# The softmax chain of a group moved ahead of the next step's work in two edge passes of a graph network

### What does this kernel compute?

```python
# second layer (attention): grouped by origin
scores = jnp.einsum('ehd,ehd->eh', q[origin], k[dest]) * scale * edge_weights
e = jnp.exp(scores - segment_max(scores, origin)[origin])
attn = e / (segment_sum(e, origin)[origin] + 1e-16)
vals = segment_sum(attn[..., None] * v[dest], origin)
...
# third layer (GATv2): grouped by dst, self loops added
e = leaky_relu(xl[src] + xr[dst], 0.2)
score = jnp.einsum('ehc,hc->eh', e, att)
alpha = jnp.exp(score - segment_max(score, dst)[dst])
alpha = alpha / segment_sum(alpha, dst)[dst]
out = segment_sum(alpha[:, :, None] * xl[src], dst) + bias
```

### Which lines change?

Inside the four `step` functions of `soft_pass` the same instructions stand in another order. VectorE, in the first step after a group, begins with the scans of the maxima, then takes the edge terms, the links, the messages and the subtraction of the maxima, and only then compares the places and adds to the accumulator. TensorE sends the links back right after it has made them, and turns the weights, ahead of the next step's expansion; ScalarE takes the exponentials and writes out the weights ahead of the next step's two copies. The message part that ScalarE hands on comes behind those copies, but for the step of the weights.

```diff
--- before.py
+++ after.py
@@ -1200,9 +1200,6 @@
                         until(act, diff_ready, q)
                         act.activation(score[:].rearrange("p n e -> p (n e)"), ps[:, 3, 0:score.shape[1] * P], ACT.Copy
                                        ).then_inc(score_kept, 1)
-                    if has(k, 1):
-                        lower(k + 1, i + 1)
-                        select(k + 1, (i + 1) % RING)
                     if i % SLOTS == 1 and has(k, -SLOTS - 1):
 
                         act.wait_ge(weights_turned, q + 1)
@@ -1210,7 +1207,6 @@
                         act.activation(shares[:, par].rearrange("p t (a h) -> p t a h", h=H), share_ps, ACT.Copy)
                         act.activation(fades[:, par, :], fades_ps, ACT.Copy).then_inc(weights_ready, 1)
                         act.wait_ge(weights_ready, q + 1)
-                    if has(k, -LAG):
                         hand(k - LAG, (i - LAG) % RING)
                     if i % SLOTS == 0 and has(k, -SLOTS):
 
@@ -1221,6 +1217,11 @@
                         act.wait_ge(weighed, 2 * q + 1)
                         act.activation(fade[:, 0:1], decay[:, 1:2], ACT.Identity, bias=minus[0:H, 0:1]
                                        ).then_inc(weighed, 1)
+                    if has(k, 1):
+                        lower(k + 1, i + 1)
+                        select(k + 1, (i + 1) % RING)
+                    if i % SLOTS != 1 and has(k, -LAG):
+                        hand(k - LAG, (i - LAG) % RING)
                 pipeline(act, K, RING, LAG, step)
 
             @blk.tensor
@@ -1258,14 +1259,16 @@
                 def step(g, k, i, has):
                     if isinstance(k, int) and k == 0:
                         expand(0, 0, 0)
-                    if has(k, 1):
-                        expand(k + 1, (i + 1) % RING, g + (i + 1) // RING)
                     q, par = g * 2 + i // SLOTS - 1, (i // SLOTS + 1) % 2
                     if i % SLOTS == 0 and has(k, -SLOTS):
 
                         pe.wait_ge(ends_ready, q + 1)
                         pe.matmul(link_ps, of_head[:], ends[:].rearrange("p a j -> p (a j)"), start=True, stop=True
                                   ).then_inc(linked, 1)
+                        pe.wait_ge(links_ready, q + 1)
+                        pe.matmul(back_ps, to_head[:],
+                                  links[:, par, :].rearrange("h (a c) -> h a c", a=2)[:, :, 0:CHUNKS],
+                                  start=True, stop=True).then_inc(back, 1)
                     if i % SLOTS == 1 and has(k, -SLOTS - 1):
 
                         pe.wait_ge(weighed, (q + 1) * 2)
@@ -1276,6 +1279,8 @@
                             pe.transpose(ps[:, 4, P:2 * P], mark[:], m.ident[:])
                         pe.transpose(ps[:, 4, 0:P], share[:], m.ident[:])
                         pe.transpose(fades_ps, fade[:], m.ident[0:H, 0:H]).then_inc(weights_turned, 1)
+                    if has(k, 1):
+                        expand(k + 1, (i + 1) % RING, g + (i + 1) // RING)
                     if has(k, 0):
                         now = g * 2 + i // SLOTS
                         if i % SLOTS == 0:
@@ -1289,12 +1294,6 @@
                             ins = pe.matmul(scores, block[:, (CHUNKS - 1 - j) * H:(CHUNKS - 1 - j) * H + P],
                                             edge[:, i % 2, t * P:(t + 1) * P], start=j == 0, stop=j == CHUNKS - 1)
                         ins.then_inc(scored, 1)
-                    if i % SLOTS == 0 and has(k, -SLOTS):
-
-                        pe.wait_ge(links_ready, q + 1)
-                        pe.matmul(back_ps, to_head[:],
-                                  links[:, par, :].rearrange("h (a c) -> h a c", a=2)[:, :, 0:CHUNKS],
-                                  start=True, stop=True).then_inc(back, 1)
                     if has(k, -LAG):
 
                         c, slot = k - LAG, (i - LAG) % RING
@@ -1430,14 +1429,19 @@
                     if isinstance(k, int) and k == 0:
                         find(0, 0, 0)
                         find(1, 1, 0)
+                    q, par = g * 2 + i // SLOTS - 1, (i // SLOTS + 1) % 2
+                    links_due = i % SLOTS == 0 and has(k, -SLOTS)
+                    if links_due:
+                        tops(q, par, g - 1 + i // SLOTS)
                     if has(k, 0):
                         dve.wait_ge(low_ready, k + 1)
                         dve.tensor_tensor(edge[:, i % 2, :], ps[:, i % 2, :], edge[:, i % 2, :],
                                           ALU.mult if attn else ALU.max).then_inc(edge_ready, 1)
-                    q, par = g * 2 + i // SLOTS - 1, (i // SLOTS + 1) % 2
-                    links_due = i % SLOTS == 0 and has(k, -SLOTS)
                     if links_due:
-                        tops(q, par, g - 1 + i // SLOTS)
+                        chain_tiles(q, par)
+                        if has(k, -LAG):
+                            messages(k - LAG, (i - LAG) % RING)
+                        weigh(q, par)
                     if has(k, 2):
                         find(k + 2, (i + 2) % RING, g + (i + 2) // RING)
                     if has(k, -LAG - 1):
@@ -1447,18 +1451,12 @@
                             hold(dve, win_dve_in[slot // SLOTS], (g + 1 - (i < LAG + 1)) * 16, spare)
                         at = tile_values(m, dve, win_dve[0:1, slot // SLOTS,
                                                          (slot % SLOTS) * STEP:(slot % SLOTS + 1) * STEP], NT - 1)
-                        add(c, slot, (0, 1), at, group)
-                    if links_due:
-                        chain_tiles(q, par)
-                    if has(k, -LAG - 1):
-                        add(c, slot, (2, 3), at, group)
-                    if has(k, -LAG):
+                        add(c, slot, range(STEP), at, group)
+                    if has(k, -LAG) and not links_due:
                         slot = (i - LAG) % RING
                         if slot % SLOTS == 0:
                             dve.wait_ge(weights_ready, g * 2 + slot // SLOTS + 1 - 2 * (i < LAG))
                         messages(k - LAG, slot)
-                    if links_due:
-                        weigh(q, par)
                 pipeline(dve, K, RING, LAG + 1, step)
                 dve.wait_ge(added, K * STEP)
```

### What did one profiled run look like?

How to read it: one execution, slowest core, us unless ns; L and a number is a source line. 1 busy time by engine, 2 the same in 40 slices (tenths; PEclk the granted TensorE clock), 3 DMA queues, 4 the chain that set the end, 5 groups by cost and what they waited for, 6 DMA issues and landing times. The chain is left out here.

```text
span 16942.3 us, 345835 instructions
## 1 busy us (share of the span) xinstructions
PE 11214.8 (66%) x79557; PEld 9538.9 (56%) x79558; DVE 10133.7 (60%) x34846; ACT 3438.5 (20%) x9473; POOL 10337.0 (61%) x10474
## 2 busy tenths in 40 slices
PE   5656555457777666666478777627788772777774
PEld 4645544356666566565467666525666661555553
DVE  4578887634444455554766666686666667555555
ACT  0011111111111111111022222102222221333332
POOL 0057777567777677776266666406777760777771
PEclk6567777655555555555799999869999995888887
DMA  3200000122222333334344444412333342444343
GB/s 109 63 16 8 8 8 8 46 38 36 36 36 36 60 90 90 90 90 83 99 125 125 124 124 125 84 35 73 77 77 77 77 67 74 97 97 98 97 97 55
DMA packets 1346901, 1209.27 MB, mean 71 GB/s; under 512 B 460157, under 2 KB 1198401, under 8 KB 1344967
## 3 DMA queue, kind: packets, MB, share of 16 engines
q0 software_dynamic: 391168, 614.74, 16.8%
q1 hardware_dynamic: 731782, 491.27, 11.3%
q10 hardware_dynamic: 223808, 101.62, 2.2%
HBM read 1119.38 MB, written 133.79 MB: 74 GB/s over the span
## 5 line engine op out<-in xcount | busy, mean ns | idle before, releaser
L1149 POOL DMA_INDIRECT s_rows<-t_xl,s_rec x1760 | 1736.6, 987 | 1352.9 <-DMA s_rec<-src_slots 615.7
L1149 POOL DMA_INDIRECT s_rows<-t_kv,s_rec x1760 | 1716.5, 975 | 1141.9 <-issue 515.1
L2075 POOL DMA_INDIRECT s_rows<-t_h,s_idx x1760 | 1722.3, 979 | 964.7 <-issue 528.6
L1742 POOL DMA_INDIRECT s_rows<-t_ssrc,s_idx x1760 | 1695.1, 963 | 716.0 <-issue 535.2
L842 POOL DMA_INDIRECT rec_by_src<-sort_rec_out,sort_pos_i x1664 | 1733.8, 1042 | 621.0 <-issue 520.2
L1525 POOL DMA_INDIRECT s_rows<-t_gat,s_rec x1760 | 1728.8, 982 | 595.5 <-issue 535.6
L1427 DVE TENSOR_TENSOR acc<-acc,ps 128x136 f32 (+1 forms) x3520 | 1051.3, 299 | 685.1 <-PE ps L1312 207.4
L1312 PE MATMUL ps<-s_msg,s_sel 128*128 128x136 f32 (+1 forms) x7040 | 1084.3, 298 | 378.2 <-DVE acc L1427 153.9
L1249 PE MATMUL ps<-s_hot,own 128*128 128x128 bf16 x10560 | 1245.0, 230 | 0.1
L1312 PEld LDWEIGHTS ps<-s_msg,s_sel 128*128 128x128 f32 x7040 | 911.6, 193 | 490.2 <-issue 295.7
L1249 PEld LDWEIGHTS ps<-s_hot,own 128*128 x10560 | 964.6, 100 | 186.6 <-issue 0.7
(11 more groups left out here) (404 smaller groups left out, 25480.8 us busy)
## 6 DMA issues: line engine op xcount, KB each, us to landing
s_place<-place_rows SPq DMA_DIRECT2D x2200, 128.0 KB
s_attr<-attr_rows SPq DMA_DIRECT2D x1760, 25.0 KB
s_flags<-flag_rows SPq DMA_DIRECT2D x330, 128.0 KB
attr_rows<-in_edge_attr ACTq DMA_DIRECT2D x16, 2600.0 KB
tile_rec<-rec_rows SPq DMA_DIRECT2D x1872, 2.1 KB
s_rows<-t_ssrc,s_idx POOLq DMA_INDIRECT x1760
s_rows<-t_gat,s_rec POOLq DMA_INDIRECT x1760
s_rows<-t_kv,s_rec POOLq DMA_INDIRECT x1760
```

Of the source, the lines that this page charges most:

```text
L1149: pool.indirect_dma_start(out=rows[:, i, t, :], out_offset=None, in_=table, in_offset=bass.IndirectOffsetOnAxis(ap=other, axis=0)).then_in ...
L1742: pool.indirect_dma_start(out=rows[:, i, t, :], out_offset=None, in_=m.t_ssrc, in_offset=bass.IndirectOffsetOnAxis(ap=idx[:, i // SLOTS, a ...
L2075: pool.indirect_dma_start(out=rows[:, i, t, :], out_offset=None, in_=m.t_h3, in_offset=bass.IndirectOffsetOnAxis(ap=idx[:, i // SLOTS, (i ...
```

### How long did it take before?

| | |
|---|---|
| time before, median of 3 runs (lowest, highest) | 16943.81 us (16936.56, 16959.23) |
| the profiled execution: its time, and its span | 16944.58 us, 16942.3 us |
| mean granted TensorE clock | 0.724 |
| busy, TensorE products | 11214.8 us (66%) |
| busy, VectorE | 10133.7 us (60%) |
| busy, ScalarE | 3438.5 us (20%) |
| busy, GpSimd | 10337.0 us (61%) |
| L1149 gathers of layer two (t_kv), x1760 | 1716.5 us, 975 ns each |
| L1149 gathers of layer three (t_xl), x1760 | 1736.6 us, 987 ns each |

### Did it help?

The kernel now needs 1.0% less time.

The kernel after the change takes 16773.70 us (median of 4 runs, 16765.46 to 16794.56), before it 16947.69 us (median of 4 runs beside it): 0.9899 of the time before, with a 95% interval of 0.9884 to 0.9914, so it is faster by 1.0%. The profiled execution spans 16763.1 us.

What follows compares the result with a forecast made beforehand. GpSimd was taken to bound the two softmax passes, with at most about 486 us to gain; keeping 0.5 us a group in layer two and 0.4 in layer three, 110 × 0.9 = 99 us, gave 16,845 us, range 16,660 to 17,020.

Steps and rivals of the forecast that it cites:

- What bounds the two passes: In both softmax passes GpSimd bounds the kernel: 22.7 us a group in layer two, 22.2 in three, waits 2.6 and 1.8.
- The first messages after a chain come 3 us earlier, and that wait goes: In layer two's timeline, messages at about 9812.4 instead of 9815.40, so GpSimd's 2.66 us wait there goes.
- The wait moves to the second messages: Next step's messages stay at about 9820, 7.5 us after the first; GpSimd waits some 2 us there instead.
- A gain of 0.5 us a group in layer two: Layer two's softmax pass, 110 groups: 0.5 us a group kept as gain.
- A gain of 0.4 us a group in layer three: Layer three's softmax pass, 110 groups: 0.4 us a group kept as gain.
- TensorE holds layer two at about 22 us: TensorE, standing still for the scans and links, bounds the group at about 22 us too.
- The forecast's way to the slower side: TensorE, in order, idles more from early waits than GpSimd saves: group 0.6 us longer, about 17,075 us; slower 0.25.

### Why the prediction held in its direction and range, and which term was too small

The forecast was 16,845 us in a range of 16,660 to 17,020, a gain of 99 us; the measured time is 16773.70 us, a gain of 174 us. The direction and the range held, the size did not come out well: one term was less than half of what was measured.

- **What bounds the two passes: right.** The forecast said that GpSimd's gathers set the time of a group, plus a wait for VectorE's messages of 2.6 us a group in layer two and 1.8 in layer three. GpSimd waited 288.5 and 227.5 us for messages over the two passes before the change, 516.0 in all, and 307.4 us after it. This wait is where the gain comes from: it fell by 208.6 us, of which the gathers and their issue gaps took about 33 back.
- **The first messages after a chain come 3 us earlier, and that wait goes: right, but for a rest in layer two.** From the ends (the last result of VectorE's scans for the maxima) to these messages it took 4.23 us on average in layer two and 4.40 in layer three, and takes 1.22 in both. GpSimd's mean idle time before the gather that they free fell from 2.44 to 0.61 us in layer two and from 1.95 to 0.39 in layer three; 0.30 of it is the gap that each gather has.
- **The wait moves to the second messages: near in layer two, far too large in layer three.** The forecast had them 7.5 us behind the first, with a wait of some 2 us there. They come 7.0 and 6.9 us behind. In layer two GpSimd's idle time there was longer than the usual gap in 90 of 108 groups and 1.62 us on average; all its waits for messages make 239.9 / 110 = 2.2 us a group, where the forecast left 2.1. In layer three that was so in 20 of 108 groups, with 0.57 us on average, and all its waits for messages make 0.6 us a group, where the forecast left 1.4.
- **A gain of 0.5 us a group in layer two: near.** The pass got shorter by 71.3 us, 0.65 us in each of its 110 groups.
- **A gain of 0.4 us a group in layer three: the term that failed.** It was 103.6 us, 0.94 a group. The forecast worked out the second wait in layer two's timeline alone, took it that TensorE, standing still for the scans and links, holds a group at about 22 us in both passes, and left layer three 1.4 us of wait for it. There the wait for messages fell from 227.5 to 67.5 us, a group takes 2368.8 / 110 = 21.5 us, and of these (1778.4 + 523.8) / 110 = 20.9 us are GpSimd's own gathers and issue gaps. By place, a group lost 1.56 us of idle time at the first messages and got 0.25 back at the second, and its gathers took 0.38 us more, as they grew from 987 to 1010 ns each.
- **TensorE holds layer two at about 22 us: right in number, for another reason.** After the change a group of layer two takes 2447.9 / 110 = 22.3 us, but TensorE's granted clock fell from 0.96 to 0.91 in the same stretch (9400 to 9900 us). With small products put into TensorE's idle stretches of this layer the clock went to 1.00, the pass took 2375.8 us (21.6 us a group), and the kernel 16706.17 us (0.9861 of the time before). So it was not the standing still by itself that held the group, but the clock that it cost, about 72 us. Part of that the kernel before lost too, at 0.96: in proportion to the clock, an estimate from these figures, some 40 of the 72 us came with the change, more than the 32 us by which layer two's gain stayed under layer three's.

**The main cause of the gain** is that the whole chain, from the scans through the links to the turned weights, moved ahead on three engines at once, so that both batches of messages that hang on it come earlier, and GpSimd's waits for messages fell from 516.0 to 307.4 us. None of the four parts of the change that were run alone keeps the gain. With the early links but the weights where they were, the kernel took 17289.62 us (1.021 of before): the second messages came 8.5 us behind the first and GpSimd waited 3.80 us for them. With the early weights but the links where they were, it took 17539.10 us (1.036): ScalarE stood still 7.58 us in front of exponentials whose input was late; its copies behind them, whose input was there at 9810.0 us in the trace, started at 9814.45, and TensorE's sums waited 4.02 us for the message part that comes after these. With all but VectorE's order it took 17122.67 us (1.011): TensorE stood still for 1.35 us for the links, where it is 0.61 with the whole change. With VectorE's order alone it took 17669.02 us (1.043): TensorE's sums waited 2.80 us for additions that now came behind the chain, and GpSimd 4.70 us for the second messages. The forecast's way to the slower side, an engine that works in order standing in front of an early wait, shows plainest where ScalarE takes the weights early. In the whole change ScalarE stands still for 4.70 us at the same place, but its wait ends at 9808.85 us in the trace, before the input of its copies is there at 9809.17.

What stays open: in the four partial kernels, how much of the loss is the waits and how much the clock that fell with them (0.83 to 0.92 in the stretches of the two layers looked at) was not taken apart, and ScalarE's order was not put back alone. Why GpSimd hardly waits for the second messages in layer three is not shown either; the clock alone does not explain it, since layer two with its clock at 1.00 was still held there in 78 of 108 groups.

### What carries over to other kernels?

A chain that passes over several in-order engines is moved as a whole: put first on some of them only, it can make an engine stand still in front of a late input with ready work queued behind, and each of the parts here lost 1.1 to 4.3% where the whole gained 1.0%. When a wait of the engine that sets the pace is taken away, look for the next thing it waits for before counting the gain, here the second messages, and count each pass by itself and over all its groups, not by one of them: the chain shown here had 0.99 us of idle time at the second messages, its pass 1.62 on average. Then read the granted clock of the same stretch before and after: a chain that runs with TensorE idling beside it can give part of the gain back, and products that nobody reads can be worth their work, here about 0.4% of the kernel's time.

### What did the runs show of the hardware?

In layer two TensorE's clock fell after short idle stretches. After the change, an idle of 1.75 us ahead of the turning of the rows is followed by work at half pace: eight score products take 2.02 us, where they take 1.11 us in other steps. The timeline of TensorE there:

```profile
9579.16 0.63 PE L1244 MATMUL ps<-ident,s_rows 128*128 128x128 f32 x4 [1.75 <-DMA s_rows<-t_kv,s_rec]
9579.62 1.29 PE L1250 MATMUL ps<-s_hot,own 128*128 128x128 bf16 x12
9580.75 0.54 PE L1256 MATMUL ps<-ident,s_hot 128*128 128x128 bf16 x4
9581.08 2.02 PE L1294 MATMUL ps<-s_edge,s_block 128*128 128x128 f32 x8
```

The granted clock (the column before the last two) goes there from full speed, 2.4 GHz, to half of it, 1.2 GHz:

```profile
9580.00:9580.50 0.50, 0.50 (x7) 0.39 (x5) 0.00 (x0) 0.00 (x0) 0.42 (x1) 1.00 0.57 129
9581.00:9581.50 0.50, 0.50 (x5) 0.50 (x4) 0.00 (x0) 0.50 (x2) 0.50 (x1) 0.50 0.40 94
```

The fall comes 1.6 us after the work has begun again, and it hits products that had nothing to do with the wait. The Trainium skill tells of such a swing between the two levels in its page "TensorE: Matmul & The Clock Gate", section "A second HAM failure mode: psum-queue depth-cycling", for a kernel whose TensorE idles briefly and often between groups of matmuls; this case's trace agrees, with 0.91 in layer two, and 1.00 once the idle stretches were filled.

In layer three a gather took GpSimd 987 ns on average before the change and 1010 after it, at the same median (944 and 945 ns). The trace shows where: the one gather of each group that runs beside the end of VectorE's subtraction (s_share and s_mark) took 1453 ns on average after the change and 973 before, which is 0.48 us in each of 109 groups, 52 us, more than the whole growth of 41.8. One of them, with what VectorE did meanwhile:

```profile
12507.41 1.58 POOL L1149 DMA_INDIRECT s_rows<-t_xl,s_rec  x1 [0.30 <-issue]
12507.43 0.27 DVE L1397 TENSOR_TENSOR s_share<-s_score,s_peak 128x128 f32<-128x128 f32 x1
12507.63 0.27 DVE L1399 SCALAR_TENSOR_TENSOR s_mark<-s_flags,s_peak 128x128 f32<-128x128 bf16 x1
12507.83 0.33 DVE L1345 TENSOR_SCALAR s_hot<-s_place,lane 128x512 bf16<-128x512 bf16 x1
```

With VectorE's order put back alone a gather of this layer took 961 ns on average, but with VectorE's new order alone 974, less than before the change. So VectorE's order has a part in it together with the others; which of its instructions, no run shows.
